# Layer 2's keys made three heads ahead, its normed rows divided among three engines, its tile statistics taken behind each x add

### What is the reference?

```python
x = x + tanh(g_xattn[0]) * L0_xattn(layernorm(x), ctx)
x = x + tanh(g_ffn[0]) * L0_ffn(layernorm(x))          # 8 experts of rank 16, softmax gate
x = x + tanh(g_xattn[1]) * L1_xattn(layernorm(x), ctx, mask)
x = x + tanh(g_ffn[1]) * L1_ffn(layernorm(x))
...
def L1_xattn(h, kv, mask):                             # 32 heads of 128
    y = h * rsqrt(mean(h * h) + EPS) * ln_weight
    q, k, v = y @ w_q.T, kv @ w_k.T, kv @ w_v.T        # each to 4096 features
    score = where(mask, q @ k.T + position_bias, -inf)
    return h + (softmax(score) @ v) @ w_out.T          # h is layernorm(x)
```

### Which lines change?

The keys of heads 0, 1 and 2 are made ahead of the steps, and step i makes the keys of head i // 2 + 3, so the key buffer holds four heads in place of two and the last steps make no keys. Thirteen pieces in place of four are made within layer 1: six key halves and the values v0 to v6, between its normed tiles, behind its projections and between its output tiles. The last projection of the experts stands behind the logits, with its first half ahead of them, and both use the same two PSUM banks. In layer 2's norm the eight tile statistics stand behind the x add of the tile; the row operation of VectorE takes a combined scale, ScalarE adds the gated normed rows to x as x * (1 + r g) - m r g, and GpSimd multiplies the row by ln_weight. Four small operations make those scales. The mask and ln_weight are loaded one phase earlier. The diff, without index changes and the order of SBUF buffers:

```diff
-EARLY = {"L1": 4, "L2": 8, "L3": 8}
+EARLY = {"L1": 13, "L2": 8, "L3": 8}
...
         self.steps = self.NU + self.lag_o
+        self.ahead = 3
...
             v = [("v", 0, b) for b in tiles]
-            self.first = [("k", 0, t) for t in both] + v[:6] + [norm[0], v[6]] + norm[1:5]
-            self.first += [q[0], norm[5], v[7], norm[6], norm[7], q[1]]
+            self.first = [("k", h, t) for h in range(self.ahead) for t in both] + v[:7]
+            self.first += norm[:2] + [v[7]] + norm[2:6] + [q[0]] + norm[6:] + [q[1]]
         if self.name == "L2":
...
-        return self.order[:{"L1": 1, "L2": KT, "L3": KT}[self.name]]
+        return self.order[:{"L1": self.ahead, "L2": KT, "L3": KT}[self.name]]
...
         if self.name == "L1":
-            return [("q", t, 0, KT), ("k", t, 0, KT)]
+            return [(kind, t, 0, KT) for kind in "qk" if self.made_head(i, kind) < self.heads]
         if self.name == "L2":
             ahead = [("q", 0, 0, KT)] if i == 0 else []
             return ahead + [("q", 1 - t, 0, 1), ("q", 1 - t, 1, KT - 2), ("q", 1 - t, KT - 1, 1)]
         return [("q", t // 2, t % 2 * 2, 2)]
-    def made_head(self, i):
+    def made_head(self, i, kind="q"):
+        if self.name == "L1" and kind == "k":
+            return i // self.U + self.ahead
         return (i + 1 if self.name == "L2" else i) // self.U + 1
     def pieces(self, i):
-        return [(kind, self.made_head(i), half) for kind, half, kt, n in self.parts(i) if kt + n == KT]
+        return [(kind, self.made_head(i, kind), half) for kind, half, kt, n in self.parts(i) if kt + n == KT]
...
 NORM_ORDER = {
-    0: [("early", 2), ("early", 3)] + [("ln", j) for j in range(5)]
-    + [("R", 0), ("ln", 5), ("ln", 6), ("ln", 7), ("R", 1)]}
+    0: [("early", 3), ("early", 4), ("ln", 0), ("ln", 1), ("early", 5), ("ln", 2), ("ln", 3), ("early", 6),
+        ("ln", 4), ("ln", 5), ("R", 0), ("ln", 6), ("ln", 7), ("A", 0), ("R", 1)]}
+EARLY_BEHIND = {"A": (7,), "turned": (8,), "out1": (9,), "out3": (10,), "out7": (11, 12)}
 for _n in (1, 2):
...
             if n == 0:
-                order = [(L.name, c) for c in L.keys] + early + [(L.name, ("o", r)) for r in range(4)]
+                order = [(L.name, c) for c in L.keys] + early[:1] + [(L.name, ("o", r)) for r in range(4)] + early[1:]
             else:
...
-            for k in range(RING):
-                split_next(k, 0, RING)
-            with pool.Fori(0, STREAM_LEN // RING - 2) as it:
+            for c in range(RING, ROWS_AT):
+                split_next(c % RING, c // RING - 1, RING)
+            pool.wait_ge(phase_in["L1"], 32)
+            for b in range(B):
+                pool.wait_ge(ln_rows, B * LN2 + b + 1)
+                pool.tensor_tensor(probs[:, b % 2, :], probs[:, b % 2, :], A1["ln_w"][:, :], ALU.mult)\
+                    .then_inc(ln_y, 1)
+            for c in range(ROWS_AT, 4 * RING):
+                split_next(c % RING, c // RING - 1, RING)
+            with pool.Fori(0, STREAM_LEN // RING - 4) as it:
                 for k in range(RING):
-                    split_next(k, it, 2 * RING)
+                    split_next(k, it, 4 * RING)
...
                         attended_turn(b)
+                        if b == B - 1:
+                            early(1, 2)
                     if 0 <= g < 2 * L.UNITS:
...
                 s, buf, norm = FS[n], MIX[n], 2 * n + 1
-                def piece(no, what, t):
+                def piece(what, t):
                     c = f_chunk(n, (what,))
                     wait_norm(norm, (t + 1) * (B // 2))
-                    if no == 2:
-                        pe.wait_ge(AS[n + 1]["j_out"], ATT[n + 1].early)
-                    by_feature((S + J)[no][:, :], c, "x", t, last=True).then_inc(s["proj"], 1)
+                    if n == 0 and what == "A":
+                        pe.wait_ge(s["low"], 2 * t + 1)
+                    by_feature(S[t][:, :], c, "x", t, last=True).then_inc(s["proj"], 1)
                     owed[0] += t
+                def early_behind(place):
+                    for no in EARLY_BEHIND.get(place, ()) if n == 0 else ():
+                        early(1, no)
...
                     else:
-                        piece(i, kind, i)
-                pe.wait_ge(s["low"], 2)
+                        piece(kind, i)
+                pe.wait_ge(s["low"], 2 if n else 3)
                 for b in range(B):
                     m = pe.transpose(T[:, 8 * b:8 * b + 8], buf["lowT" if n else "lgT"][LOGITS[n], tokens(b)],
                                      ident[LOGITS[n], LOGITS[n]])
                 m.then_inc(s["l_turned"], 1)
                 if n == 0:
-                    for t in range(2):
-                        piece(2 + t, "A", t)
+                    piece("A", 1)
+                early_behind("A")
                 outs = 0
...
                     turn_weights()
+                    early_behind("turned")
                 c = f_chunk(n, ("B",))
...
                     mm3(O[b % 2][:, :], h, ring(c), True, True, last=True).then_inc(s["outp"], 1)
-                owed[0] += 1
+                    owed[0] += b == B - 1
+                    early_behind(f"out{b}")
...
                         act.activation(p, p, ACT.Exp).then_inc(s["exp"], 1)
+                    if k in (L.UNITS + 1, L.UNITS + 2, L.UNITS + 4):
+                        early_out(1, (k - L.UNITS) // 2)
             def attention(n):
                 L, s, buf = ATT[n], AS[n], BUF[n]
                 phase_start(act, 2 * n)
-                if n == 1:
-                    act.dma_start(buf["m8"][:, :, :], mask).then_inc(phase_in["L1"], 16)
-                    act.dma_start(buf["ln_w"][:, :], ln_weight).then_inc(phase_in["L1"], 16)
                 if n == 2:
                     act.dma_start(buf["madd"][:, :], mask_add).then_inc(phase_in["L2"], 16)
                     act.dma_start(buf["qk_w"][:, :], qk_norm).then_inc(phase_in["L2"], 16)
                 q_scale_ = {3: float(P) ** -0.5}.get(n)
+                def add_normed(b):
+                    act.wait_ge(ln_rows, B * LN2 + b + 1)
+                    act.wait_ge(s["ready"], READY)
+                    act.activation(x[:, b, :], x[:, b, :], ACT.Identity, bias=nt[:, 1, b:b + 1],
+                                   scale=nt[:, 0, b:b + 1]).then_inc(s["added"], 1)
...
                         norm_hi(2 * n, what[2])
+                        if n == 1:
+                            add_normed(what[2])
                         continue
...
                     else:
-                        low_out(i)
+                        low_out(kind, i)
                 act.wait_ge(s["probs"], 1)
                 act.activation(buf["pr"][:, :, :], buf["pr"][:, :, :], ACT.Exp).then_inc(s["s_exp"], 1)
                 if n == 0:
-                    low_out(2)
-                    low_out(3)
+                    low_out("A", 1)
+                early_behind("A")
                 for t in range(2):
                     act.wait_ge(s["hm"], t + 1)
                     copy(buf["h_hi"][:, half(t)], buf["hm"][:, half(t)]).then_inc(s["h_hi"], 1)
+                for place in ("turned", "out1", "out3", "out7"):
+                    early_behind(place)
...
                     dve.wait_ge(x_in_s[b // 4], 16)
+                elif n == LN2:
+                    dve.wait_ge(FS[0]["x_acc"], b + 1)
                 elif n % 2:
...
                     dve.wait_ge(ln_turned, B * n + b - 1)
-                dve.tensor_scalar(probs[:, b % 2, :], x[:, b, :], mv[:, b, 0:1], rstd[:, b:b + 1],
+                scale = nt[:, 2, b:b + 1] if n == LN2 else rstd[:, b:b + 1]
+                dve.tensor_scalar(probs[:, b % 2, :], x[:, b, :], mv[:, b, 0:1], scale,
                                   ALU.subtract, ALU.mult).then_inc(ln_rows, 1)
...
                     norm_rows(norm, b)
-                    if n == 1:
-                        rms_rows(s, buf, b, g)
...
                         if not normed:
-                            norm_stats(norm, () if n == 2 else range(B))
+                            norm_stats(norm, () if n in (1, 2) else range(B))
                             if n == 1:
-                                rms_scale(s)
+                                rms_scale(s, g)
                             if n == 2:
...
                         dve.wait_ge(s["outp"], at(L, no_f, k, it))
+                        if n == 1 and no_f(k) <= B:
+                            dve.wait_ge(s["added"], b + 1)
                         if no_f(k) > B:
...
                 rsqrt(nt[:, 0, :], nt[:, 2, :], nt[:, 1, :], s["ready"], 3, None)
-            def rms_rows(s, buf, b, g):
-                dve.wait_ge(ln_rows, B * LN2 + b + 1)
-                dve.scalar_tensor_tensor(out=x[:, b, :], in0=probs[:, b % 2, :], scalar=g, in1=x[:, b, :],
-                                         op0=ALU.mult, op1=ALU.add).then_inc(s["added"], 1)
-                if b == 0:
-                    dve.wait_ge(phase_in["L1"], 32)
```

(51 more changed lines are left out.)

### Where does the old version spend its time?

How to read it: one execution, slowest core, us unless ns; L and a number is a source line. 1 busy time by engine, 2 the same in 40 slices (tenths; PEclk the granted TensorE clock), 3 DMA queues, 4 the chain that set the end, 5 groups by cost and what they waited for, 6 DMA issues and landing times.

```text
span 2786.9 us, 45264 instructions
## 1 busy us (share of the span) xinstructions
PE 2692.4 (97%) x14736; PEld 2269.1 (81%) x14736; DVE 1778.8 (64%) x3503; ACT 1114.9 (40%) x3080; POOL 827.4 (30%) x707
## 2 busy tenths in 40 slices
PE   6997999999999999899999999999999999999998
PEld 5885788888888887777888888778878888888887
DVE  5756646446446446677998999845453666666667
ACT  3541333333333333125666666521123444444442
POOL 4002334324324324143232323245533222222210
PEclk9998999999999999999999999999999999999999
DMA  5001111101101101011111111112211110001000
GB/s 148 16 5 63 38 31 54 38 26 53 41 23 53 45 23 50 27 44 38 35 30 34 30 34 31 30 47 56 57 46 42 31 27 28 28 27 31 28 5 31
DMA packets 59789, 106.01 MB, mean 38 GB/s; under 512 B 7184, under 2 KB 11536, under 8 KB 59536
## 3 DMA queue, kind: packets, MB, share of 16 engines
q1 hardware_dynamic: 56448, 96.49, 12.4%
q10 hardware_dynamic: 3216, 7.81, 0.8%
HBM read 100.09 MB, written 2.10 MB: 37 GB/s over the span
## 4 chain that ended last, share of the span: by engine, by line
PE 92%; DVE 5%; ACT 1%; issue 1%; POOL 1%; DMA 0%; ACTq 0%; DVEq 0%; POOLq 0%
PE four L629 51%; PE outp L629 25%; PE value L629 9%; PE turned L987 4%; PE turned L751 1%; DVE stats L1648 1%; PE turned L676 0%; DVE x L1909 0%; DVE xt_lo L1677 0%; PE value L676 0%; DMA raw<-in_stream 0%; DVE probs L1672 0%; DVE x L2121 0%; PE turned L629 0%; POOL w_lo L604 0%
## 5 line engine op out<-in xcount | busy, mean ns | idle before, releaser
L600 POOL TENSOR_TENSOR w_hi<-raw,zero 128x512 fp32r<-128x512 f32 x347 | 371.5, 1071 | 1811.7 <-PE four L629 619.7
L1909 DVE SCALAR_TENSOR_TENSOR x<-outp,g_inv,x 128x512 f32<-128x512 f32 x768 | 548.5, 747 | 337.1 <-PE outp L629 336.5
L604 POOL TENSOR_TENSOR w_lo<-raw,w_hi 128x512 fp32r<-128x512 f32 x352 | 454.3, 1291 | 31.5 <-ACT w_hi L1268 4.3
L629 PE MATMUL four<-xt_hi,w_lo 128*128 128x512 f32 x1024 | 429.7, 420 | 5.4 <-DVE xt_lo L1677 4.7
L629 PE MATMUL four<-xt_hi,w_hi 128*128 128x512 f32 x1024 | 404.8, 395 | 0.0
L629 PE MATMUL four<-xt_lo,w_hi 128*128 128x512 f32 x1024 | 403.4, 394 | 0.0
L629 PE MATMUL outp<-w_hi,a_lo 128*128 128x512 f32 x800 | 327.7, 410 | 17.1 <-DVE a_lo L2008 7.6
L629 PE MATMUL outp<-w_hi,a_hi 128*128 128x512 f32 x800 | 317.2, 396 | 0.0
L629 PE MATMUL outp<-w_lo,a_hi 128*128 128x512 f32 x800 | 317.0, 396 | 0.0
L1475 ACT ACTIVATE probs<-probs,top 128x128 f32<-128x128 f32 x512 | 199.6, 391 | 211.5 <-DVE top L1953 126.3
L1268 ACT ACTIVATE pT<-turned 128x512 f32<-128x512 f32 x320 | 192.4, 601 | 203.5 <-PE turned L987 145.6
(11 more groups left out here) (285 smaller groups left out, 4900.1 us busy)
## 6 DMA issues: line engine op xcount, KB each, us to landing
raw<-in_stream SPq DMA_DIRECT2D x352, 256.0 KB, 2.6
ctx_raw<-in_ctx_t ACTq DMA_DIRECT2D x4, 512.0 KB, 6.2
x<-in_x_in ACTq DMA_DIRECT2D x2, 1024.0 KB, 10.7
kz<-kT SPq DMA_DIRECT2D x32, 64.0 KB, 2.7
pb<-in_position_bias ACTq DMA_DIRECT2D x1, 2048.0 KB, 8.1
out<-x SPq DMA_DIRECT2D x8, 256.0 KB, 2.0
qw<-in_qweight ACTq DMA_DIRECT2D x1, 768.0 KB, 3.9
ln_w<-in_ln_weight ACTq DMA_DIRECT2D x1, 256.0 KB, 2.8
```

Source lines behind the costliest of these rows:

```text
L600: pool.tensor_tensor(w_hi[:, k, :], raw[:, k % RAW, :], zero[:, :].to_broadcast([P, D]), ALU.add)\
L604: pool.tensor_tensor(w_lo[:, k, :], raw[:, k % RAW, :], f32(w_hi[:, k, :]), ALU.subtract)\
L629: m = pe.matmul(out_, l, r, start=start, stop=stop, skip_group_check=True)
L1909: dve.scalar_tensor_tensor(out=x[:, b, :], in0=O[no_f(k) % 2][:, :], scalar=scale, in1=x[:, b, :], op0=ALU.mult, op1=ALU.add)\
```

### What were the times without the change?

| | |
|---|---|
| median of 3 runs | 2785.54 us (2781.24 to 2787.31) |
| the profiled execution | 2788.8 us, span 2786.9 us, mean granted clock 0.988 |
| TensorE matmuls busy | 2692.4 us (97%) |
| VectorE, ScalarE, GpSimd busy | 1778.8, 1114.9, 827.4 us |
| TensorE busy from 200 to 305 us | 80.6 us of 105 us |
| TensorE busy from 305 to 345 us | 40.0 us of 40 us |

### What was expected?

TensorE was taken to bound the kernel, busy 2692.4 of 2786.9 us; 13 us from an earlier query half plus 11 us from the steps, less 3 us of waits, gave about 21 us: 2764 us, range 2755 to 2776 us.

### Faster or slower?

New time over old: 0.9969, so close to no change.

The kernel takes 2777.98 us in the median of 10 runs (2774.42 to 2781.29), against 2785.86 us before, also of 10 runs: a ratio of 0.9969, with a 95% interval from 0.9960 to 0.9978. It is faster by about 8 us, where 21 us were forecast. The profiled execution took 2780.31 us, with a span of 2778.5 us.

What follows compares the result with a forecast made beforehand.

Steps and rivals of the forecast that it cites:

- the forecast had it 13 us shorter: Between the two attentions: earlier mixture, statistics and row work let the last query half before layer 2's steps begin about 13 us earlier.
- TensorE has 24.4 us of holes, and work moved there is free: Transition from 200 to 305 us: TensorE idles 24.4 us, partly at low clock, and the change moves work into those holes.
- 11.0 us leave the path in the steps: Layer 2's attention steps: four key pieces of 2.76 us each leave the full steps, taking 11.0 us off the path.
- The mixture starts 3 us earlier: Layer 1's mixture: five of six value pieces go behind its projections and outputs, and it starts 3 us earlier.
- The statistics behind each add give 4 us: Layer 2's norm: 4.86 us of bare statistics run behind each x add instead, leaving about 0.6 us, a 4 us gain.
- 1 us forecast: Scale chain of layer 2's norm: its extra small operations give back about 1 us.
- Seven of the twelve us of row work: Layer 2's norm rows: moving two operations to ScalarE and GpSimd saves up to 12.1 us; 7 counted because of the hand-over.
- the 3 us held back for remaining waits: Transition: waits that stay, with the clock still dipping after each, take some 3 us of the gain.
- The strongest way to the other side: Transition: GpSimd's rows queue behind weight splits, value pieces hold up the mixture's outputs; 2792 us; chance of slower 0.03.

### Why was the prediction right in its direction and wrong in its size?

**What the gain of 8 us is.** It is the key work that left layer 2's steps. With the keys one head ahead again and all else kept, the kernel took 2784.20 us against 2787.20 us of the kernel before, and 2777.98 against 2785.86 us with the change. The steps are 9.1 us shorter. The stretch between the two attentions, from the turning of the last attended tile to the last query half, took 90.9 us before and 90.5 us after: it took up 11.0 us of key pieces without growing, but it did not shrink, and the forecast had it 13 us shorter. That is the main cause of the miss, and the largest part of it that a run sets apart is the place of two value pieces between the outputs of the mixture (layer 1's expert part): with these two moved behind the last output the stretch took 84.5 us.

**"TensorE has 24.4 us of holes, and work moved there is free."** Right in part. The holes from 200 to 305 us shrank from 24.4 to 18.9 us. With the four key halves taken out of it the stretch was 4.3 us shorter, so 6.7 of their 11.0 us were free.

**"11.0 us leave the path in the steps."** Mis-sized: 9.1 us. A step without keys takes 8.24 us and not 10.51 - 2.76 = 7.75 us, as its four outputs follow one another and wait for VectorE's 0.76 us x adds to free one of two banks.

**"The mixture starts 3 us earlier."** Right at the logits, which came 40.2 us behind the turning before and 36.8 us after; but the mixture's first output came only 2.1 us earlier (47.7 us in place of 49.8 us). Between the two, VectorE's eight copies of the experts' gate weights took 3.12 us and not 1.17 us: GpSimd was splitting a weight chunk beside them, and before the change it was idle there. What the copies cost the outputs was not tried apart. A value piece in front of the logits waited 3.55 us for its weight chunk and ran 4.59 us at the low clock; with it behind the logits they came at 33.8 us.

**"The statistics behind each add give 4 us."** This step failed. The value pieces v3 and v4 (the values of batch tiles 3 and 4), put between the mixture's outputs, held them up, and VectorE, at 0.65 us of add and 0.60 us of statistics for a tile, still had four adds and five statistics ahead of it when the output behind v4 ended (at 264.3 us; the aggregation began at 270.0 us). From the first output to the aggregation of the statistics the time rose from 13.0 to 14.6 us. With the two pieces behind the last output it was 10.9 us. So the statistics could give 2.1 us, as VectorE then needs 1.25 us for an add and the statistics of a tile and the outputs wait for it, and the pieces between cost 3.7 us. With the scale chain, 0.7 us longer (1 us forecast), the first row came 67.8 us behind the turning, and 67.6 us before (2.1 us earlier, then 1.6 and 0.7 us later); forecast was 6 us earlier. With v3 and v4 behind the last output and all else kept it came at 64.2 us.

**"Seven of the twelve us of row work."** The prediction counted that much for moving two row operations of each tile from VectorE to ScalarE and GpSimd. This step failed too: the time from the first row to the last query half fell from 23.4 to 22.7 us. With both operations back on VectorE and all else kept it was 26.5 us, so the division brought 3.8 us, and not all of that by shorter row work: with the rows on VectorE, GpSimd's weight splits ran beside the last of them, and four operations took 2.6 us longer than in the kernel before.

Part of the step was lost on TensorE. Before the change the value pieces v2 to v6 ran there through the scale chain and the rows. With v2, v3 and v4 made earlier, v5 and v6 ended at 272.9 us and left it idle for 4.84 us ahead of the first turned row; it fell to the low clock, and the value piece v7 and the first query half, which stand between the tiles, took 4.59 and 4.35 us, where they take 2.76 us at full clock (the query half took 3.84 us before the change). Filling that wait with 21 discarded matmuls brought the time from 22.7 to 20.2 us. The granted clock from 270 to 280 us was 0.85 as changed and 1.00 with the filling. The Trainium skill, page "TensorE: Matmul & The Clock Gate", section "What's actually happening", says that the default is the throttled state and that "activity releases the throttle"; the traces agree, with 1.00 where the wait was filled and 0.85 where it was not. The same page, section "Wait — 56ns, not 53.3ns?", gives 426.7 ns from start to start of a cold matmul of 512 columns and 215.7 ns of a warm one; the traces have 0.43 us at the low level and, for 12 matmuls in 2.76 us, 0.23 us at the full one, and the latter decides here.

The rest of what was missing in the rows lies, as far as the chain shows, in the hand-over: a row passes ScalarE's xt_hi (0.50 us), VectorE's xt_lo and the next row (0.69 and 0.91 us; a row that ran beside no GpSimd multiply took 0.54 us) and GpSimd's multiply (1.27 us), all in series, since VectorE issues the next row only behind the tile's xt_lo. That order was not tried the other way, so this part is argued and not shown.

**The sum.** Forecast was 13 + 11 - 3 = 21 us. Measured from landmark to landmark: 0.5 us in the stretch and 9.1 us in the steps, 9.6 us. Missing are 6.2 us up to the first row, 6.3 us in the rows and 1.9 us in the steps; the 3 us held back for remaining waits were far too little. With v3 and v4 moved behind the last output the stretch took 84.5 us in place of 90.5 us (2774.94 us in all), so their place alone accounts for 6.0 us of it; with v0 moved behind the logits as well it took 83.4 us (2772.34 us in all), which makes 7.1 us. The direction held because one term came out near its size, the keys out of the steps.

**The strongest way to the other side** named blocked outputs and rows behind weight splits, with a loss. The first half is what happened, in a smaller size: the value pieces did block the outputs. GpSimd's rows did not queue behind splits: it waited for VectorE's rows seven times, 13.3 us in all.

### What carries over to other kernels?

Idle time of the bounding engine is room for its other work only where that work doesn't stand in front of the chain that ends the idle time: place filler behind the last instruction that feeds the waiting engine, and not between its predecessors. Work taken out of a wait should be counted twice, as the work and as the clock of what follows; here a wait of 4.84 us cost 2.5 us more behind it. And a step that loses a piece is no shorter by the whole piece if the piece had also covered a bank's turnover.

### What did the runs show of the hardware?

ScalarE's x * scale + bias over 128x512 from SBUF, with both from a column for each partition, took 0.80 to 0.82 us, where its copies of 128x512 out of PSUM took 0.60 us; the row operation that was moved there had cost VectorE 0.76 us. GpSimd's multiply of 128x512 took 1.27 us against VectorE's 0.75 us. So both moved operations became longer, and the division can pay only because the three engines overlap.

VectorE's work from SBUF took longer in several places where GpSimd worked beside it. The 128x512 row operation took 0.54 us alone. Three of them began within a GpSimd multiply after the change, and each ended 0.28 to 0.29 us behind the multiply, after 1.00, 0.98 and 0.56 us. The eight copies of the experts' gate weights took 1.17 us with GpSimd idle, and 3.12 us with two GpSimd split operations in the first 2.5 us of them. With the row operations back on VectorE, a split operation of 1.29 us took 1.60 us beside them. No run was made to set this apart from other causes.

In the window from 275 to 285 us the granted clock was 0.66 after the change, though TensorE was busy for 7.24 us of it. The wait had ended at 277.7 us, and the matmuls behind it ran at the low level until 283.6 us. So the cost of a wait stands in the busy time behind it, and not in the idle time alone.
